# Two attention layers and two expert layers on eight cores: layer 0 in another order, the value bias at the end, an own bank for the last down products

## The diff under test

Loads: the query weights move behind layer 0's experts, the biases ahead of them, and each piece of the context and of the experts lies in memory without gaps. Layer 0: PE adds the mean piece by piece into the product's own bank (the sums of a piece as a broadcast operand against W2 / 6404), x too is added there, and LayerNorm 1 reads that bank; the products of query and key weights move behind the experts, into the wait for LayerNorm 2; the `up` of experts 3 to 7 is done in three half-precision passes, for which POOL makes the low halves. Value bias: its weights are loaded a second time near the end, and its eight products are put into the last group's output, in three portions, with x. LayerNorm 3 reads that bank. Layer 1's experts: the last `down` writes another bank, `gated(1)` comes ahead of `route()`, the last gating is in two halves. The table of Exp is loaded in step 13. The diff, cut to its core:

```diff
+LATE_WO_FROM = TOTAL - SLOTS
+LATE_WO_SLOT = LATE_WO_FROM % SLOTS
...
 def context_piece(i):
-    cuts = [0, 7, 14, 21, 28, 35, 41, 46, KT]
+    cuts = [0, 7, 14, 21, 28, 35, 42, 48, KT]
     return slice(P * cuts[i], P * cuts[i + 1])
+def part_of(flat, cols):
+    return flat[cols.start * P:cols.stop * P].rearrange("(p w) -> p w", p=P)
...
-    def vector(self, dve, link, split=None, meanwhile=lambda: None):
+    def vector(self, dve, link, split=None, meanwhile=lambda: None, source=None):
         nc = self.nc
-        link(nc.vector.bn_stats(self.stats[:], self.x[:]))
+        source = self.x[:] if source is None else source
+        link(nc.vector.bn_stats(self.stats[:], source))
         nc.vector.bn_aggr(self.mv[:], self.stats[:]).then_inc(self.var_ready, 1)
         dve.wait_ge(self.var_ready, 1)
         dve.wait_ge(self.rooted, 1)
         link(nc.vector.reciprocal(self.rstd[:], self.std[:]))
-        nc.vector.tensor_scalar(self.xn[:], self.x[:], self.mv[:, 0:1], self.rstd[:],
+        nc.vector.tensor_scalar(self.xn[:], source, self.mv[:, 0:1], self.rstd[:],
                                 ALU.subtract, ALU.mult).then_inc(self.normed, 1)
...
-        self.aw.load_queries(sp)
+        self.aw.load_biases(sp)
         sp.dma_start(self.b2[:], src["b2"]).then_inc(self.b2_loaded, 16)
         for i in range(EXPERT_PARTS):
             cols = slice(i * (E // EXPERT_PARTS) * FF, (i + 1) * (E // EXPERT_PARTS) * FF)
-            sp.dma_start(self.up[:, cols], src["up0"][:, cols]).then_inc(self.up_loaded[i], 16)
-            sp.dma_start(self.down[:, cols], src["down0"][:, cols]).then_inc(self.down_loaded[i], 16)
-        ctx_tiles = src["ctx_tiles"].rearrange("p (k d) -> p k d", d=D)
+            sp.dma_start(self.up[:, cols], part_of(src["up0"], cols)).then_inc(self.up_loaded[i], 16)
+            sp.dma_start(self.down[:, cols], part_of(src["down0"], cols)).then_inc(self.down_loaded[i], 16)
+        self.aw.load_queries(sp)
         for i in range(PIECES):
-            sp.dma_start(self.ctx[:, tile_piece(i), :], ctx_tiles[:, tile_piece(i), :]).then_inc(self.ctx_loaded[i], 16)
+            cols = slice(tile_piece(i).start * D, tile_piece(i).stop * D)
+            sp.dma_start(self.ctx[:, tile_piece(i), :], part_of(src["ctx_tiles"], cols).rearrange("p (k d) -> p k d", d=D)).then_inc(self.ctx_loaded[i], 16)
         self.aw.load_values(sp)
...
+HALVES_FROM = 3
+SPLITS = [3, 4, 5, "piece", 6, 7, "piece", "piece", "piece"]
...
+    up_low, up_high = (first.up.bitcast(dt).rearrange("p (n two) -> p n two", two=2)[:, :, i] for dt, i in ((FP16, 0), (BF16, 1)))
+    x_h, x_l = (spare(0).bitcast(FP16)[:, i * TOK:(i + 1) * TOK] for i in range(2))
+    x_high, x_low, up_rests = sem("xT1_high"), sem("xT1_low"), sem("up0_rests")
+    sums, w2T_mean = small(PIECES), spare(0)
...
-        for i in range(PIECES):
-            if i == LOW_EARLY:
-                set_pairs()
-                pool.wait_ge(base_set, 1)
-                pool.wait_ge(shifted, 1)
-                nc.gpsimd.tensor_tensor(ex[:], base[:], ex[:], ALU.pow).then_inc(exped, 1)
-                pool.wait_ge(gates_ready, 1)
+        def split_piece(i):
             pool.wait_ge(ctxT_high, i + 1)
             nc.gpsimd.tensor_tensor(ops.ctxT_l[:, context_piece(i)], ctxT[:, context_piece(i)],
                                     ops.ctxT_h[:, context_piece(i)], ALU.subtract).then_inc(ctxT_low, 1)
+        def split_up(e):
+            w = slice(e * FF, (e + 1) * FF)
+            pool.wait_ge(first.up_loaded[e // part], 16)
+            nc.gpsimd.tensor_tensor(up_low[:, w], first.up[:, w], up_high[:, w], ALU.subtract).then_inc(up_rests, 1)
+        for i in range(LOW_EARLY):
+            split_piece(i)
+        set_pairs()
+        pool.wait_ge(base_set, 1)
+        pool.wait_ge(shifted, 1)
+        nc.gpsimd.tensor_tensor(ex[:], base[:], ex[:], ALU.pow).then_inc(exped, 1)
+        pool.wait_ge(gates_ready, 1)
+        pieces = iter(range(LOW_EARLY, PIECES))
+        for what in SPLITS:
+            if what == "piece":
+                split_piece(next(pieces))
+            else:
+                split_up(what)
...
         ln0.tensor(pe)
         pe.wait_ge(ln0.ready, 1)
         pe.wait_ge(first.l0_loaded, 32)
-        nc.tensor.matmul(linear_ps[:, 0:D], xT0[:], first.w1T, start=True, stop=False)
+        nc.tensor.matmul(linear_ps[:, 0:D], ident[:], x[:], start=True, stop=False)
+        nc.tensor.matmul(linear_ps[:, 0:D], xT0[:], first.w1T, start=False, stop=False)
         nc.tensor.matmul(linear_ps[:, 0:D], ones[0:1, :], first.bias, start=False, stop=False)
-        for i in range(1, PIECES - 2):
+        pe.wait_ge(scaled_w2, 1)
+        for i in range(1, PIECES - 4):
             pe.wait_ge(ctxT_loaded[i], 16)
-            keep_warm(nc, up_ps[0], ones16, 20)
+            add_mean(i - 1)
+            keep_warm(nc, up_ps[0], ones16, 14)
+        add_mean(PIECES - 5)
         pe.wait_ge(wgn_ready, 1)
         nc.tensor.transpose(b2_ps[0:GATE_DIM, 256:256 + E], wgn[:], ident[0:E, 0:E]).then_inc(wgn_turned, 1)
-        keep_warm(nc, up_ps[0], ones16, 6)
+        keep_warm(nc, up_ps[0], ones16, 14)
         pe.wait_ge(wgnT_ready, 1)
         nc.tensor.matmul(router_ps[:, 0:E], first.w_redT, wgnT[:], start=True, stop=True).then_inc(router_done, 1)
-        pe.wait_ge(ctxT_loaded[PIECES - 2], 16)
-        keep_warm(nc, up_ps[0], ones16, 8)
-        pe.wait_ge(ctxT_loaded[PIECES - 1], 16)
-        keep_warm(nc, up_ps[0], ones16, 16)
-        pe.wait_ge(mean_ready, 1)
-        nc.tensor.matmul(linear_ps[:, 0:D], mean_rows[:], first.w2T, start=False, stop=True).then_inc(linear_done, 1)
-        keep_warm(nc, b2_ps, ones16, 4)
-        pe.wait_ge(first.aw.queries_loaded, 32)
-        multiply(0)
-        multiply(1)
+        add_mean(PIECES - 4)
+        keep_warm(nc, up_ps[0], ones16, 12)
+        add_mean(PIECES - 3)
+        keep_warm(nc, up_ps[0], ones16, 6)
+        add_mean(PIECES - 2)
+        add_mean(PIECES - 1).then_inc(linear_done, 1)
+        keep_warm(nc, b2_ps, ones16, 28)
         ln1.tensor(pe)
-        multiply(2)
+        keep_warm(nc, b2_ps, ones16, 6)
         pe.wait_ge(router_ready, 1)
...
+            if e >= HALVES_FROM:
+                pe.wait_ge(x_high, 1)
+                pe.wait_ge(x_low, 1)
+                pe.wait_ge(up_rests, e + 1 - HALVES_FROM)
             for f in range(FC):
                 w = slice(e * FF + f * P, e * FF + (f + 1) * P)
-                last = nc.tensor.matmul(up_ps[e % 2][:, f * TOK:(f + 1) * TOK], first.up[:, w], xT1[:], start=True, stop=True)
+                out = up_ps[e % 2][:, f * TOK:(f + 1) * TOK]
+                if e < HALVES_FROM:
+                    last = nc.tensor.matmul(out, first.up[:, w], xT1[:], start=True, stop=True)
+                else:
+                    nc.tensor.matmul(out, up_high[:, w], x_h, start=True, stop=False)
+                    nc.tensor.matmul(out, up_low[:, w], x_h, start=False, stop=False)
+                    last = nc.tensor.matmul(out, up_high[:, w], x_l, start=False, stop=True)
             last.then_inc(up_done, 1)
...
-            link(nc.vector.reduce_sum(sums[:, i:i + 1], ctxT[:, real_keys(context_piece(i))], AX))
-            if i == 3:
+            nc.vector.reduce_sum(sums[:, i:i + 1], ctxT[:, real_keys(context_piece(i))], AX).then_inc(summed, 1)
+            if i == 0:
+                dve.wait_ge(first.l0_loaded, 32)
+                nc.vector.tensor_scalar(w2T_mean, first.w2T, 1.0 / KEYS, None, ALU.mult).then_inc(scaled_w2, 1)
...
-        nc.vector.reduce_sum(mean[:], sums[:], AX).then_inc(summed, 1)
-        dve.wait_ge(router_done, 1)
-        nc.vector.tensor_copy(router[:], router_ps[:, 0:E]).then_inc(router_ready, 1)
+        def take_router():
+            dve.wait_ge(router_done, 1)
+            nc.vector.tensor_copy(router[:], router_ps[:, 0:E]).then_inc(router_ready, 1)
         dve.wait_ge(linear_done, 1)
-        link(nc.vector.tensor_tensor(x[:], x[:], linear_ps[:, 0:D], ALU.add))
-        ln1.vector(dve, link)
+        ln1.vector(dve, link, source=linear_ps[:, 0:D], meanwhile=take_router)
+        link(nc.vector.tensor_copy(x[:], linear_ps[:, 0:D]))
...
+        nc.vector.tensor_copy(x_h, turn_ps[:, TOK:2 * TOK]).then_inc(x_high, 1)
+        dve.wait_ge(x_high, 1)
+        nc.vector.tensor_tensor(x_l, turn_ps[:, TOK:2 * TOK], x_h, ALU.subtract).then_inc(x_low, 1)
...
+        sp.wait_ge(pv_done, LATE_WO_FROM + 1)
+        sp.dma_start(late_wo, first.src["wo"]).then_inc(late_wo_loaded, 16)
...
-        def value_bias_out():
-            pe.wait_ge(bias_spread, 1)
-            pe.wait_ge(q_low, PAIRS)
-            for pair in range(PAIRS):
-                done = nc.tensor.matmul(value_bias_ps, first.value_bias[:, pair * TOK:(pair + 1) * TOK], aw.wo[:, pair * D:(pair + 1) * D],
-                                        start=pair == 0, stop=pair == PAIRS - 1)
-            done.then_inc(bias_full, 1)
+        def add_value_bias(pairs):
```

(145 more changed lines are left out.)

91 lines of the change are left out of this document (42 added, 49 removed).

## The computation

```python
x = x + L0_xattn(layernorm(x), ctx)   # ln(x) @ W1.T + mean over 6404 keys of (ctx @ W2.T) + b
x = x + L0_ffn(layernorm(x))          # 8 experts, gelu(x w1 + b1) w2 + b2; the router's best one counts, times its softmax score
x = x + L1_xattn(layernorm(x), ctx)   # 16 heads of 64 over the 6404 keys: softmax(Q K / 8) V, all with biases, then Wo
x = x + L1_ffn(layernorm(x))          # a shared expert plus the best of 8: gelu(x w1) * (x w2) @ w3
```

## The kernel as it stood

| | |
|---|---|
| time, median of 3 runs | 367.04 us (366.47 to 368.12) |
| profiled execution: its time, its span on the slowest core | 367.18 us, 365.2 us |
| spans of the eight cores | 362.9 to 365.2 us, granted clock 0.999 to 1.0 |
| PE, DVE, ACT, POOL busy | 95%, 83%, 72%, 69% of the span |
| DMA | 21.04 MB, most of it in the first 47 us |

### One profiled run, no edit

How to read it: one execution, slowest core, us unless ns; L and a number is a source line. 1 busy time by engine, 2 the same in 40 slices (tenths; PEclk the granted TensorE clock), 3 DMA queues, 4 the chain that set the end, 5 groups by cost and what they waited for, 6 DMA issues and landing times.

```text
span 365.2 us, 10653 instructions; the slowest of 8 cores (362.9 to 365.2 us)
## 1 busy us (share of the span) xinstructions
PE 347.9 (95%) x4549; PEld 326.4 (89%) x4549; DVE 301.9 (83%) x421; ACT 264.5 (72%) x361; POOL 250.6 (69%) x168
## 2 busy tenths in 40 slices
PE   0998999999999999999999999999999999999996
PEld 0988989888998999899989999999999999898896
DVE  3752389989898989899999989898989889995575
ACT  2655779787778778877788778777777685895352
POOL 2627299137767777887778878667776776989690
PEclk9999999999999999999999999999999999999999
DMA  7999900600000000000000000000000003920000
GB/s 169 315 290 335 317 30 2 260 1 2 2 2 3 2 2 2 2 2 3 2 2 2 2 3 2 2 3 2 2 2 0 4 2 106 337 82 2 2 2 9
DMA packets 5296, 21.04 MB, mean 58 GB/s; under 512 B 873, under 2 KB 1282, under 8 KB 4866
## 3 DMA queue, kind: packets, MB, share of 16 engines
q1 hardware_dynamic: 5250, 20.37, 17.3%
HBM read 20.30 MB, written 0.07 MB: 56 GB/s over the span
## 4 chain that ended last, share of the span: by engine, by line
PE 80%; DMA 5%; DVE 4%; ACT 3%; POOL 3%; SPq 2%; issue 2%; DVEq 0%; ACTq 0%
PE psum L745 11%; PE psum L771 11%; PE psum L749 11%; PE psum L746 11%; PE psum L773 11%; PE psum L772 11%; DMA score_ring<-in_up 5%; POOL score_ring L960 3%; PE psum L517 2%; PE psum L504 2%; ACT score_ring L862 1%; SPq L295 1%; DVE running_max L1017 1%; PE psum L799 1%; PE psum L139 1%
## 5 line engine op out<-in xcount | busy, mean ns | idle before, releaser
L960 POOL TENSOR_TENSOR score_ring<-score_ring 128x1024 f16<-128x1024 f32 (+1 forms) x100 | 186.0, 1864 | 75.2 <-ACT score_ring L872 75.0
L771 PE MATMUL psum<-ctx_h,score_ring 128*128 128x129 f16 x816 | 143.1, 221 | 1.3 <-POOL score_ring L960 1.2
L773 PE MATMUL psum<-ctx_h,score_ring 128*128 128x129 f16 x816 | 143.2, 219 | 0.0
L772 PE MATMUL psum<-ctx_l,score_ring 128*128 128x128 f16 x816 | 143.1, 218 | 0.0
L1059 DVE TENSOR_TENSOR score_ring<-score_ring,psum 128x1024 f32<-128x1024 f32 (+1 forms) x104 | 123.0, 1191 | 0.5 <-PE psum L787 0.5
L862 ACT ACTIVATE score_ring<-psum 128x1024 f32<-128x1024 f32 (+1 forms) x91 | 91.7, 1008 | 41.3 <-issue 23.7
L872 ACT ACTIVATE score_ring<-score_ring 128x1024 f32<-128x1024 f32 (+1 forms) x104 | 107.3, 1037 | 15.3 <-DVE score_ring L1059 14.2
L745 PE MATMUL psum<-region 128*128 128x256 f16 x408 | 111.3, 273 | 0.8 <-DVE running_max L1017 0.5
L749 PE MATMUL psum<-region 128*128 128x256 f16 x408 | 111.2, 273 | 0.2 <-DVE region L987 0.2
L746 PE MATMUL psum<-region 128*128 128x256 f16 x408 | 111.2, 273 | 0.0
L1017 DVE TENSOR_TENSOR running_max<-psum,running_max 128x1024 f32<-128x1024 f32 x77 | 94.1, 1222 | 18.5 <-ACT score_ring L862 16.1
(11 more groups left out here) (177 smaller groups left out, 371.7 us busy)
## 6 DMA issues: line engine op xcount, KB each, us to landing
ctx_raw<-in_up SPq DMA_DIRECT2D x1, 2304.0 KB, 9.6
region<-in_gate SPq DMA_DIRECT2D x1, 2304.0 KB, 10.9
region<-in_down SPq DMA_DIRECT2D x1, 2304.0 KB, 16.6
score_ring<-in_ctxT SPq DMA_DIRECT2D x5, 448.0 KB, 6.7
score_ring<-in_up SPq DMA_DIRECT2D x4, 512.0 KB, 17.6
score_ring<-in_down SPq DMA_DIRECT2D x4, 512.0 KB, 18.2
ctx_raw<-in_ctx_tiles SPq DMA_DIRECT2D x5, 384.0 KB, 21.8
ctx_raw<-in_ctx_tiles SPq DMA_DIRECT2D x3, 448.0 KB, 19.1
```

Of the source, the lines that this page charges most:

```text
L771: nc.tensor.matmul(out, high(t)[:, p], ops.ctx_h[:, tile, 0:AUG], start=begin, stop=False, skip_group_check=True)
L772: nc.tensor.matmul(out[:, 0:D], high(t)[:, p], ops.ctx_l[:, tile, :], start=False, stop=False, skip_group_check=True)
L773: last = nc.tensor.matmul(out, low(t)[:, p], ops.ctx_h[:, tile, 0:AUG], start=False, stop=end, skip_group_check=True)
L960: nc.gpsimd.tensor_tensor(low(t)[:, 0:w], slot(t)[:, 0:w], high(t)[:, 0:w], ALU.subtract).then_inc(rest_done, 1)
```

## Expected

PE, 95% busy, was taken to bound the kernel nearly everywhere. Layer 0 gives 3.5 us, the value bias nothing, the end 1.0: 4.5 to 4.7 us off, so 362.4 us, range 360.2 to 365.0.

## Measured

Change in run time: -1.4%.

The changed kernel takes 361.84 us (median of 4 runs, 361.27 to 362.51) beside 367.04 us for the kernel before (median of 3 runs); the ratio is 0.986 with a 95% interval of 0.9832 to 0.9888, so 4.1 to 6.2 us are gained. The measured time lies inside the predicted 360.2 to 365.0 us. The profiled execution took 361.27 us, its span is 359.1 us. (Executions in which whole cores ran at a lower clock throughout are left out of all times and ratios; of the sixth experiment that leaves two times and, as cores that kept their clock, 44 cores of eight executions, six of them in its profile.)

The account below looks back on a forecast made before the run.

Parts of the forecast that it names:

- The forecast of 3.5 us for layer 0: Layer 0: mean, load wait, `up` in halves and products moved into LayerNorm 2 together gain 3.5 us.
- The mean: Layer 0, last context sum to LayerNorm 1: one product, some 0.6 us in place of 1.6, 1.0 us off.
- The load wait: Layer 0: PE's 1.19 us wait for the experts' second part goes with the query weights loaded behind them.
- The `up` in halves: Layer 0's experts: 0.67 us in place of 0.89 per `up`, 1.1 us over five experts; POOL's halves keep ahead.
- LayerNorm 2: End of layer 0: products moved behind the experts run during LayerNorm 2 at little cost, perhaps 0.2 us gained.
- The value bias: Eight float32 products, 1.8 us: out of step 15 gives perhaps half, back at the end costs about 0.9; together nothing.
- LayerNorm 3: At the end: loses an addition, but 34 fillers (1.90 us) still stand ahead of its transpose, so nothing gained.
- The end: Layer 1's experts: last `down` without its wait 0.45 us and slightly shorter, earlier gating up to 0.4; 1.0 us in all.
- The way to slower: Query weights land late, scores start during loads, end bias falls on the path: 369 us; slower given 0.04.

Follow-up runs that it names:

- the sixth experiment: The changed kernel with ten filler products added ahead of the first scores; 361.44 and 362.37 us, ratio to the kernel before 0.9854 (0.9769 to 0.9939).

## Review

### Why the prediction was right, and where its steps were off

The prediction said 362.4 us, 4.5 to 4.7 us off (its terms add up to 4.5), and 361.84 us were measured, 0.986 of the time before. The main cause is that layer 0 is shorter by 3.3 us on the typical core: the first scores start at 40.6 us in place of 43.95. Of that about 1.5 us are an earlier LayerNorm 1 and 1.5 us are shorter experts (14.1 us in place of 15.6). The end adds 1.2 us. The forecast of 3.5 us for layer 0 came out near 3.3 partly by luck: one of its terms, a load wait of 1.19 us, was there on two of eight cores only, and two gains that it did not name, earlier sums (0.8 us) and a wait of PE for the gates that went (about 0.6 us), took its place.

- **The mean: 1.0 us by fewer links between the last context sum and LayerNorm 1.** Mis-sized: these links shrank from 1.60 to 1.07 us, 0.53, since two float32 products of PE and their wait (1.06 us on DVE) still stand there. What the prediction didn't see is that the sums themselves end earlier: 1.45 us on core 1, at 19.00 in place of 20.45 us, and 0.8 us in the median over the cores. In the profile before, DVE idled 2.22 us on core 1 for a 16 x 8 transpose (1.0 us in the median) and summed the last two pieces only after it; PE had 100 fillers ahead of that transpose. With 51 in place of these 100 in the kernel before, and the transpose's operand one piece earlier, the sums ended 0.6 us earlier in the median, and that idle time was gone on all cores; laying the loads out without gaps left them where they were (19.2 us in place of 19.3). With 100 fillers put back into the changed kernel the first `up` came 2.75 us later and the kernel took 364.89 us. The PSUM — Partial Sum Buffer page of the Trainium skill states, in its section "Engine vs sequencer instructions", that matmuls start and complete in program order. This trace agrees, as the transpose started only when the fillers before it were through, at 18.57 us, and 2.1 us earlier where fewer stood there.
- **The load wait: 1.19 us by moving the query weights back.** Read from the slowest core, and taken as a fixed amount. On the kernel before only two of eight cores waited for the experts at all (two others for the query weights, 0.8 and 1.0 us). Yet with the earlier LayerNorm the order is worth more, not less: with the query weights put ahead of the experts again, PE waited on all eight cores (0.5 to 1.6 us; on six for a part of the experts, on two only for the halves that POOL makes of one), layer 0 ended 2.0 us later and the kernel took 364.96 us.
- The prediction added these two as if they were independent, and they are not. Fewer fillers alone, in the kernel before, started LayerNorm 1 0.5 us earlier in the median and left the time as it was (ratio 1.0019, 0.9999 to 1.0039), as PE then waited for the query weights and the experts' parts on the cores where it came too early; loads without gaps alone gave nothing either (1.0037, 1.0 to 1.0074). With the earlier LayerNorm the old load order made all eight cores wait. So two chains, sums and loads, end at the same place, and the change shortened both. How much the two give together in the kernel before was not tried, and the costs of undoing them one at a time, 2.75 and 2.0 us of layer 0's end, can't be set against the 3.25 us gained: the first put the sums 1.1 us later than the kernel before has them, the second holds a fall of the clock.
- **The `up` in halves: 1.1 us.** Held, a little less: 0.67 us for one in the trace as forecast, and 14.95 in place of 14.1 us for the experts with float32 put back, 0.85 us; POOL kept ahead. The `down` behind each `up` in halves takes 0.95 us in place of 0.89, which takes 0.3 us back.
- **A wait that the prediction put at nothing.** With float32 put back the experts still took 14.95 us in place of 15.6 before, though six of the eight cores before had no load wait in them. On six cores PE had waited 0.3 us with the gates' transpose, until ACT had copied a product of query and key weights; from the `up` ahead of it to the `down` behind it was 1.47 us before and is 1.00 with float32 put back. These products now stand behind the experts. That the whole 0.6 us comes from there is read from the traces and was not tried alone.
- **LayerNorm 2: 0.2 us.** Held: 4.5 us from the last `down` to the first scores in place of 4.65.
- **The value bias: nothing in sum.** Held: from the first scores to the last weighing 290.6 us in place of 290.8 on the typical core, and from there to layer 1's first `up` 5.05 in place of 5.2 us. PE waited 0.7 and 0.5 us for DVE there before; no wait of PE is left, with five of the eight products behind the last weighing. How the 1.8 us of products that left the middle split between gain and new waits wasn't tried alone.
- **LayerNorm 3: nothing, as 34 fillers stand ahead of its transpose.** Held: 1.90 us of fillers stand there as before.
- **The end: 1.0 us.** 19.8 us from layer 1's first `up` to the last addition in place of 20.95, on core 1 19.8 in place of 21.0: 1.2 us, of which 0.47 is the wait of the last `down` for the addition before it, and 0.39 a wait of an earlier `down` for ACT; both are gone. The last `down` itself didn't shrink, 1.13 us in place of 1.14.
- **The way to slower**, late query weights, didn't come about: PE took up the query products at 37.07 us straight after the last `down`.

One thing was not foreseen. In the trace of the changed kernel one core has the clock of PE granted at half for about three us of the first scores, and that core is 1.6 us longer (292.2 in place of 290.6 us for its scores and weighing); four more of 32 cores have the same mean clock, 0.995, one or two in each execution. Products of 64 rows and of two columns now fill the wait for LayerNorm 2, where 30 full fillers had stood among them, yet seven cores ran these same products at full clock. That it goes with the fillers, a run shows: with ten of them put back none of 44 cores fell, but the first scores began 0.5 us later on all cores, and the kernel took 361.44 and 362.37 us. It is not shown to be a cost of the change: in its executions beside the experiments the kernel before has a mean clock of 0.995 or less on 28 of 284 cores, in 21 of 35 executions, at a place that no trace of it holds. The TensorE: Matmul & The Clock Gate page of the Trainium skill, section "What's actually happening", gives the engine two states, 1.2 and 2.4 GHz. By that 0.50 in the rows is the lower one. In quarters of a us the trace has 0.50 from 40.25 to 43.5 us and 1.00 from 43.75, so the rows at 0.60 and 0.70 are stretches in which it changed.

### What to carry to other kernels

Before a wait is priced, look for the other chain that ends at the same place: if a second one is just as late, removing the first can be worth nothing alone. Fillers that keep an engine busy stand in its program order, so a tiny product behind them can hold up another engine's main work; look for short instructions with a long idle time before them. And read a stage on all cores, before and after, before taking the slowest one's wait or gain as the kernel's: here 1.45 us on the slowest core was 0.8 us in the median.

### What the runs showed of the hardware

The loads ran at 216 to 275 GB/s between 20 and 24 us, by core, with the DMA engines busy (0.88 to 1.04) where the parts of the context and of the experts were rows cut out of a wider matrix, and at 332 to 358 GB/s in the same stretch and order of loads with each part laid out without gaps; which of the loads in that stretch is the slow one wasn't tried apart. PE counted as busy all the time (1.00 of each us) while its granted clock was 0.50: the busy share doesn't show such a stretch, the granted clock and the number of instructions in it (6 to 8 in place of 10 to 12 per us) do.
